# A graph network with attention: scores of all eight graphs taken from the projections in place

### Which function is being tuned?

```
for l in range(2):                                   # graph layers
    m_left, m_right = h @ W_left[l].T, h @ W_right[l].T
    u = (h @ m_left.T) * triu(adj) + (h @ m_right.T) * tril(adj, -1)     # over sqrt(384)
    att = exp(u) * adj, each row divided by its sum
    h = relu(layer_norm(att @ (h @ W_lin[l].T + b_lin[l])) * ln_a[l] + ln_b[l])
x = layernorm(x + h)
q, k, v = x @ Wq.T, x @ Wk.T, x @ Wv.T + bv          # each as 12 heads of 32
a = softmax(q k^T / sqrt(384) + adj)                 # rows that are all zero are masked
x = layernorm(x + (a v) @ Wo.T + bo)
```

### What does the change do?

Only the timetable is changed. The five "stack" steps (graphs 0 to 4) leave it; each "s" becomes "direct" and each "scores0" to "scores2" becomes "direct_scores0" to "direct_scores2", at the same place in the list. The set STACKED, which is read from the timetable, becomes empty, and all eight graphs run the code that graphs 5 to 7 ran before. All other steps keep their order. The core of the diff, cut to the places of the list that differ:

```diff
...
-4:m0_1 3:var_sum 2:aggr_sum 4:m_hi0_0 3:root_sum 0:stack 2:var_sum 2:root_sum 4:m_lo0_0 2:shift_sum 3:shift_sum 3:x1
...
-3:xT_lo 5:u0 6:m_hi0_0 6:m_lo0_0 6:m0_1 5:mask0 5:side0 5:exp0 1:stack 5:att0 4:u0 6:m_hi0_1 6:m_lo0_1 0:s 4:mask0 1:v
-0:scores0 0:max0 0:scores1 0:probs0 5:ctx0 2:qk0 0:max1 0:scores2 0:probs1 0:min 2:qk1 4:edge_bias 2:qk_hi0 0:max2
...
+5:side0 5:exp0 5:att0 4:u0 6:m_hi0_1 6:m_lo0_1 0:direct 4:mask0 1:v 0:direct_scores0 0:max0 0:direct_scores1 0:probs0
...
+0:p_scale0 5:scale0 1:direct 5:shift_ctx0 2:qk_lo1 5:norm0 6:lin0 4:att0 2:qk_hi2 0:p_scale1 1:direct_scores0 2:qk_lo2
+0:p_scale2 0:pT0 1:direct_scores1 0:pT1 0:p_copy0 5:zT 1:direct_scores2 0:pT2 0:p_copy1 0:p_copy2 1:max2 1:max1 4:ctx0
...
+4:relu 7:side0 6:att0 0:y 2:direct_scores0 7:exp0 1:p_scale2 4:h_hi 6:ctx0 4:h_lo 7:lin0 2:max0 7:att0 2:probs0
+6:bn_ctx0 6:aggr_ctx0 2:direct_scores1 6:root_ctx0 4:lin1 2:max1 7:lin_bias0 2:probs1 2:direct_scores2 4:m1_0
...
+4:m_lo1_2 2:p_scale0 1:pT0 6:relu 3:direct_scores0 7:zT 4:u1 2:p_scale1 7:relu 3:max0 3:direct_scores1 1:pT1 2:p_scale2
+5:u1 1:p_copy0 3:direct_scores2 1:p_copy1 7:h_hi 7:edge_bias 1:pT2 3:probs0 5:mask1 2:pT0 5:side1 2:pT1 4:mask1 2:pT2
...
-7:xT_hi 4:stack 6:xT 7:xT_lo 5:direct 5:v_bias 6:residual 6:xT_hi 6:xT_lo 6:qk0 5:direct_scores0 5:max0
...
-6:qk_hi2 5:max2 5:nonzero 5:probs2 5:live 6:qk_lo2 4:s 7:v_bias 6:direct 4:scores0 4:max0 4:scores1 4:probs0 6:v
...
+6:qk_hi2 5:max2 5:nonzero 5:probs2 5:live 6:qk_lo2 4:direct 7:v_bias 6:direct 4:direct_scores0 4:max0 4:direct_scores1
...
```

More of the change, by code:

```diff
@@ L39 @@
 0:m_lo0_1 0:load_w4 0:w_hi5 1:masks 0:lin0 0:m_hi0_2 0:w_lo5 0:load_adj 1:edge_bias 3:load_xT 1:lin0 0:w_hi4 0:m_lo0_2
[L40 to L58, removed]
@@ L59 @@
-0:qk2 3:gain 0:qk_hi1 2:sum 0:qk_lo1 2:bn_sum 6:load_x 4:m0_0 3:sum 0:qk_hi2 3:bn_sum 0:qk_lo2 7:load_x 3:aggr_sum
-4:m0_1 3:var_sum 2:aggr_sum 4:m_hi0_0 3:root_sum 0:stack 2:var_sum 2:root_sum 4:m_lo0_0 2:shift_sum 3:shift_sum 3:x1
-4:m0_2 2:x1 4:m_hi0_1 4:m_lo0_1 2:xT 4:m_hi0_2 3:xT 2:residual 6:m0_0 2:xT_hi 4:m_lo0_2 3:xT_hi 2:xT_lo 3:residual
-3:xT_lo 5:u0 6:m_hi0_0 6:m_lo0_0 6:m0_1 5:mask0 5:side0 5:exp0 1:stack 5:att0 4:u0 6:m_hi0_1 6:m_lo0_1 0:s 4:mask0 1:v
-0:scores0 0:max0 0:scores1 0:probs0 5:ctx0 2:qk0 0:max1 0:scores2 0:probs1 0:min 2:qk1 4:edge_bias 2:qk_hi0 0:max2
@@ L64 @@
[L64 to L88, removed]
@@ L89 @@
-6:bn_sum 7:x1 2:store 6:aggr_sum 6:var_sum 4:qk_lo1 6:root_sum 7:xT 6:shift_sum 4:qk_hi2 5:v 7:residual 6:x1 4:qk_lo2
-7:xT_hi 4:stack 6:xT 7:xT_lo 5:direct 5:v_bias 6:residual 6:xT_hi 6:xT_lo 6:qk0 5:direct_scores0 5:max0
-5:direct_scores1 5:probs0 6:qk1 5:max1 5:direct_scores2 6:qk_hi0 5:min 5:probs1 6:qk2 6:qk_lo0 6:qk_hi1 6:qk_lo1 7:v
-6:qk_hi2 5:max2 5:nonzero 5:probs2 5:live 6:qk_lo2 4:s 7:v_bias 6:direct 4:scores0 4:max0 4:scores1 4:probs0 6:v
-4:max1 4:scores2 4:probs1 4:max2 5:inverse 4:nonzero 5:prob_scale 6:direct_scores0 5:p_scale0 6:direct_scores1
@@ L94 @@
[L94 to L102, removed]
+2:load_x 0:lin_bias0 0:masks 2:load_xT 0:edge_bias 0:w_lo4 3:x_hi 1:u0 0:load_w8 3:x_lo 0:u0 2:x_hi 1:lin_bias0 1:mask0
@@ new lines @@
+2:x_lo 0:load_w3 3:lin0 1:side0 0:mask0 1:exp0 0:side0 0:w_hi8 1:att0 1:ctx0 0:load_w7 3:lin_bias0 0:exp0 2:m0_0 0:att0
+1:bn_ctx0 0:w_hi3 1:aggr_ctx0 3:load_x 0:w_lo8 1:root_ctx0 3:load_adj 0:ctx0 0:w_hi7 1:spread0 2:load_adj 0:w_lo3 2:m0_1
+2:m_hi0_0 1:load_x 3:masks 3:edge_bias 0:bn_ctx0 2:edge_bias 2:masks 0:aggr_ctx0 0:w_lo7 2:m0_2 0:load_w6 2:m_hi0_1
+0:root_ctx0 0:spread0 0:scale0 0:shift_ctx0 2:m_lo0_1 0:norm0 2:lin0 2:m_lo0_0 2:m_hi0_2 0:w_hi6 2:m_lo0_2 0:zT 1:scale0
+1:shift_ctx0 3:u0 2:lin_bias0 0:relu 0:w_lo6 1:norm0 0:h_hi 1:zT 2:u0 0:h_lo 1:relu 3:mask0 0:load_w9 3:side0 0:lin1
@@ new lines @@
+2:mask0 3:exp0 3:att0 2:side0 1:h_hi 4:load_xT 2:exp0 3:ctx0 2:att0 0:lin_bias1 2:ctx0 0:w_hi9 1:h_lo 3:bn_ctx0 0:m1_0
+0:w_lo9 5:load_xT 3:aggr_ctx0 2:bn_ctx0 3:root_ctx0 0:m1_1 0:m_hi1_0 3:spread0 2:aggr_ctx0 2:root_ctx0 0:m_lo1_0
+2:spread0 2:scale0 2:shift_ctx0 3:scale0 0:m1_2 3:shift_ctx0 0:m_hi1_1 3:norm0 0:m_lo1_1 2:norm0 3:zT 0:m_hi1_2 2:zT
+1:lin1 3:relu 0:m_lo1_2 2:relu 3:h_hi 0:u1 3:h_lo 1:lin_bias1 1:u1 4:x_hi 0:mask1 0:side1 4:x_lo 3:lin1 7:load_xT 2:h_hi
+0:exp1 5:x_hi 0:att1 1:mask1 5:x_lo 1:side1 2:h_lo 0:ctx1 1:exp1 4:load_adj 3:lin_bias1 2:m1_0 0:bn_ctx1 6:load_xT
@@ new lines @@
+0:aggr_ctx1 1:att1 0:root_ctx1 4:masks 0:spread1 0:scale1 1:ctx1 0:shift_ctx1 5:load_adj 0:norm1 2:m1_1 1:bn_ctx1
+2:m_hi1_0 0:gain 1:aggr_ctx1 2:m_lo1_0 2:m1_2 2:m_hi1_1 5:masks 0:sum 0:bn_sum 1:root_ctx1 0:aggr_sum 0:var_sum 2:lin1
+1:spread1 4:load_x 0:root_sum 2:m_hi1_2 1:scale1 1:shift_ctx1 2:m_lo1_1 1:norm1 0:shift_sum 2:m_lo1_2 0:x1 1:gain
+2:lin_bias1 2:u1 0:xT 6:x_hi 2:mask1 3:u1 0:residual 1:sum 0:xT_hi 0:xT_lo 4:lin0 6:x_lo 7:x_hi 3:mask1 2:side1 5:load_x
+1:bn_sum 2:exp1 7:x_lo 2:att1 0:v 3:side1 1:aggr_sum 3:exp1 1:var_sum 4:lin_bias0 1:root_sum 3:att1 6:load_adj
@@ new lines @@
+1:shift_sum 2:ctx1 1:x1 0:v_bias 3:ctx1 2:bn_ctx1 7:load_adj 1:xT 6:masks 3:bn_ctx1 5:lin0 1:xT_hi 3:aggr_ctx1
+1:residual 1:xT_lo 2:aggr_ctx1 0:qk0 5:lin_bias0 2:root_ctx1 3:root_ctx1 2:spread1 2:scale1 7:masks 2:shift_ctx1
+3:spread1 2:norm1 3:scale1 3:shift_ctx1 0:qk1 3:norm1 2:gain 0:qk_hi0 0:qk_lo0 0:qk2 3:gain 0:qk_hi1 2:sum 0:qk_lo1
+2:bn_sum 6:load_x 4:m0_0 3:sum 0:qk_hi2 3:bn_sum 0:qk_lo2 7:load_x 3:aggr_sum 4:m0_1 3:var_sum 2:aggr_sum 4:m_hi0_0
+3:root_sum 2:var_sum 2:root_sum 4:m_lo0_0 2:shift_sum 3:shift_sum 3:x1 4:m0_2 2:x1 4:m_hi0_1 4:m_lo0_1 2:xT 4:m_hi0_2
@@ new lines @@
+3:xT 2:residual 6:m0_0 2:xT_hi 4:m_lo0_2 3:xT_hi 2:xT_lo 3:residual 3:xT_lo 5:u0 6:m_hi0_0 6:m_lo0_0 6:m0_1 5:mask0
+5:side0 5:exp0 5:att0 4:u0 6:m_hi0_1 6:m_lo0_1 0:direct 4:mask0 1:v 0:direct_scores0 0:max0 0:direct_scores1 0:probs0
+5:ctx0 2:qk0 0:max1 0:direct_scores2 0:probs1 0:min 2:qk1 4:edge_bias 2:qk_hi0 0:max2 0:nonzero 0:live 0:probs2
+5:bn_ctx0 4:side0 2:qk2 5:aggr_ctx0 1:v_bias 5:root_ctx0 2:qk_lo0 4:exp0 2:qk_hi1 0:inverse 0:prob_scale 5:spread0
+0:p_scale0 5:scale0 1:direct 5:shift_ctx0 2:qk_lo1 5:norm0 6:lin0 4:att0 2:qk_hi2 0:p_scale1 1:direct_scores0 2:qk_lo2
@@ new lines @@
+0:p_scale2 0:pT0 1:direct_scores1 0:pT1 0:p_copy0 5:zT 1:direct_scores2 0:pT2 0:p_copy1 0:p_copy2 1:max2 1:max1 4:ctx0
+1:max0 5:edge_bias 1:nonzero 6:lin_bias0 1:probs0 6:m0_2 1:min 5:relu 3:v 1:live 4:bn_ctx0 6:m_hi0_2 5:h_hi 1:probs1
+5:h_lo 0:oT 4:aggr_ctx0 6:m_lo0_2 4:root_ctx0 5:lin1 4:spread0 0:o_hi 4:scale0 1:probs2 4:shift_ctx0 0:o_lo 3:v_bias
+6:u0 5:lin_bias1 4:norm0 1:inverse 7:u0 1:prob_scale 6:mask0 1:p_scale0 6:side0 4:zT 6:exp0 7:mask0 2:direct 1:p_scale1
+4:relu 7:side0 6:att0 0:y 2:direct_scores0 7:exp0 1:p_scale2 4:h_hi 6:ctx0 4:h_lo 7:lin0 2:max0 7:att0 2:probs0
@@ new lines @@
+6:bn_ctx0 6:aggr_ctx0 2:direct_scores1 6:root_ctx0 4:lin1 2:max1 7:lin_bias0 2:probs1 2:direct_scores2 4:m1_0
+4:lin_bias1 6:edge_bias 2:max2 0:add 2:probs2 0:bn_out 7:ctx0 0:aggr_out 0:var_out 2:nonzero 6:spread0 4:m1_1 0:root_out
+4:m_hi1_0 6:scale0 7:bn_ctx0 4:m_lo1_0 7:aggr_ctx0 6:shift_ctx0 0:shift_out 2:min 7:root_ctx0 6:norm0 4:m1_2 4:m_hi1_1
+0:result 7:spread0 4:m_lo1_1 6:zT 7:scale0 4:m_hi1_2 7:shift_ctx0 2:live 3:direct 2:inverse 0:store 2:prob_scale 7:norm0
+4:m_lo1_2 2:p_scale0 1:pT0 6:relu 3:direct_scores0 7:zT 4:u1 2:p_scale1 7:relu 3:max0 3:direct_scores1 1:pT1 2:p_scale2
@@ new lines @@
+5:u1 1:p_copy0 3:direct_scores2 1:p_copy1 7:h_hi 7:edge_bias 1:pT2 3:probs0 5:mask1 2:pT0 5:side1 2:pT1 4:mask1 2:pT2
+4:side1 3:min 4:exp1 2:v 5:exp1 1:p_copy2 2:p_copy0 1:oT 2:p_copy1 5:att1 4:att1 3:max2 7:h_lo 2:p_copy2 5:ctx1 3:max1
+3:nonzero 3:probs1 3:live 7:lin1 6:h_hi 5:bn_ctx1 5:aggr_ctx1 6:h_lo 5:root_ctx1 3:probs2 4:ctx1 7:lin_bias1 6:m1_0
+5:spread1 4:bn_ctx1 5:scale1 1:o_hi 5:shift_ctx1 4:aggr_ctx1 3:inverse 5:norm1 4:root_ctx1 3:prob_scale 1:o_lo
+3:p_scale0 6:lin1 4:spread1 4:scale1 6:m_hi1_0 4:shift_ctx1 2:v_bias 4:norm1 3:p_scale1 6:m_lo1_0 3:pT0 6:lin_bias1 1:y
@@ new lines @@
+4:gain 3:p_copy0 6:m1_1 1:add 5:gain 1:bn_out 1:aggr_out 4:sum 6:m1_2 1:var_out 4:bn_sum 6:m_hi1_1 3:p_scale2 5:sum
+6:m_lo1_1 1:root_out 5:bn_sum 3:pT1 6:m_hi1_2 5:aggr_sum 3:pT2 4:aggr_sum 4:var_sum 3:p_copy1 5:var_sum 6:m_lo1_2 2:oT
+4:root_sum 3:p_copy2 5:root_sum 1:shift_out 4:shift_sum 7:u1 4:x1 5:shift_sum 1:result 4:xT 7:mask1 3:oT 2:o_hi
+4:residual 4:xT_hi 7:side1 2:o_lo 7:exp1 6:u1 3:o_hi 7:att1 1:store 4:xT_lo 3:o_lo 7:ctx1 6:mask1 3:y 5:x1 6:side1
+7:bn_ctx1 6:exp1 6:att1 7:aggr_ctx1 5:xT 7:root_ctx1 3:add 6:ctx1 5:xT_hi 5:residual 3:bn_out 2:y 6:bn_ctx1 3:aggr_out
@@ new lines @@
+7:spread1 6:aggr_ctx1 3:var_out 7:scale1 3:root_out 7:shift_ctx1 4:v 5:xT_lo 7:norm1 6:root_ctx1 3:shift_out 2:add
+3:result 7:gain 6:spread1 6:scale1 6:shift_ctx1 4:qk0 2:bn_out 6:norm1 4:v_bias 3:store 2:aggr_out 2:var_out 2:root_out
+7:sum 6:gain 4:qk1 7:bn_sum 4:qk_hi0 7:aggr_sum 7:var_sum 2:shift_out 4:qk_lo0 2:result 7:root_sum 6:sum 4:qk2 4:qk_hi1
```

(14 more changed lines are left out.)

### What does the profiler show before the change?

One profiled execution on the slowest core, in us unless ns is written; L12 is line 12 of the kernel. 1 busy time (PEld: TensorE's weight loads), 2 busy tenths in 40 slices (PEclk: granted clock), 3 DMA queues, 4 the chain that ended last, 5 costly groups with the idle time before them and its releaser, 6 DMA issues.

```text
span 222.6 us, 5031 instructions; the slowest of 8 cores (218.9 to 222.6 us)
## 1 busy us (share of the span) xinstructions
PE 192.0 (86%) x1648; PEld 144.1 (65%) x1648; DVE 171.5 (77%) x621; ACT 128.3 (58%) x367; POOL 86.2 (39%) x116
## 2 busy tenths in 40 slices
PE   5529999699999999999989999989899698647990
PEld 5427777477786488878856688568568484424850
DVE  0234887976968958579999999989888898996363
ACT  2351754846436342648695778953444476999633
POOL 2111446001388594301405015168367400557401
PEclk9956999999999999999999999999999999696799
DMA  5989595140211203222033200000101130000012
GB/s 135 256 269 279 150 292 165 33 148 0 67 56 35 85 1 84 70 71 66 18 74 73 53 31 8 3 1 0 38 2 46 43 84 11 0 0 3 1 38 106
DMA packets 14361, 16.12 MB, mean 72 GB/s; under 512 B 1920, under 2 KB 12928, under 8 KB 14208
## 3 DMA queue, kind: packets, MB, share of 16 engines
q1 hardware_dynamic: 14336, 15.80, 25.1%
HBM read 11.28 MB, written 1.57 MB: 58 GB/s over the span
## 4 chain that ended last, share of the span: by engine, by line
DVE 36%; PE 22%; DMA 12%; POOL 11%; issue 7%; ACT 6%; SPq 4%; ACTq 0%; POOLq 0%; DVEq 0%
PE psum L421 16%; DVE scores_or_probsT L876 7%; DMA input_or_hT<-xT_dram 5%; DVE minimum L892 4%; PE psum L555 3%; POOL z L1007 3%; SPq L383 3%; POOL z L1004 3%; DMA adj_T<-adjT_dram 3%; DMA stacked_or_probs<-weights_dram 2%; DVE ln_shift L826 2%; DVE sidesT_lo L742 2%; DVE w_lo L725 2%; ACT z L646 2%; DVE lin L760 2%
## 5 line engine op out<-in xcount | busy, mean ns | idle before, releaser
L421 PE MATMUL psum<-actT_hi,w_hi 128*128 128x256 f16 x144 | 40.6, 282 | 6.9 <-POOL actT_lo L983 6.7
L680 ACT ACTIVATE stacked_or_probs<-scores_or_probsT,minus_max 128x128 f32<-128x128 f32 x96 | 37.2, 391 | 9.7 <-DVE minus_max L885 8.9
L421 PE MATMUL psum<-actT_lo,w_hi 128*128 128x256 f16 x144 | 40.6, 282 | 0.0
L421 PE MATMUL psum<-actT_hi,w_lo 128*128 128x256 f16 x144 | 40.5, 281 | 0.0
L1021 POOL TENSOR_TENSOR stacked_or_probs<-stacked_or_probs,prob_scale 128x512 f32<-128x512 f32 x24 | 24.5, 1044 | 24.1 <-DVE prob_scale L922 23.3
L989 POOL TENSOR_TENSOR root<-moments,half_power 128x1 f32<-128x1 f32 x16 | 10.0, 626 | 50.7 <-DVE moments L797 50.7
L608 ACT ACTIVATE sidesT_hi<-psum 128x512 f16<-128x512 f32 x24 | 14.1, 591 | 17.9 <-PE psum L421 17.9
L742 DVE TENSOR_TENSOR sidesT_lo<-psum,sidesT_hi 128x512 f16<-128x512 f32 x24 | 16.2, 683 | 8.7 <-ACT sidesT_hi L608 8.7
L555 PE MATMUL psum<-ident,stacked_or_probs 128*128 128x128 f32 x96 | 16.1, 310 | 7.1 <-POOL stacked_or_probs L1021 5.3
L876 DVE CUSTOM_DVE_ANT_0 scores_or_probsT<-psum,edge_bias 128x128 f32<-128x128 f32 x96 | 21.8, 283 | 0.3 <-PE psum L527 0.3
L421 PEld LDWEIGHTS psum<-actT_hi,w_hi 128*128 128x128 f16 x144 | 14.6, 101 | 11.5 <-issue 6.9
(11 more groups left out here) (103 smaller groups left out, 518.0 us busy)
## 6 DMA issues: line engine op xcount, KB each, us to landing
stacked_or_probs<-weights_dram SPq DMA_DIRECT2D x7, 576.0 KB, 5.7
stacked_or_probs<-qkT SPq DMA_DIRECT2D x60, 48.0 KB, 2.0
scores_or_probsT<-weights_dram SPq DMA_DIRECT2D x3, 576.0 KB, 6.7
input_or_hT<-xT_dram SPq DMA_DIRECT2D x8, 192.0 KB, 5.6
x_nat<-x_dram SPq DMA_DIRECT2D x8, 192.0 KB, 3.5
out_dram<-x SPq DMA_DIRECT2D x8, 192.0 KB, 1.9
row<-rows_dram SPq DMA_DIRECT2D x1, 1152.0 KB, 10.8
adj_nat<-adj_dram SPq DMA_DIRECT2D x8, 64.0 KB, 3.4
```

The lines of the kernel that those rows point to most:

```text
L421: last = pe.matmul(to, lhs(lh, t), rhs(rh, t), start=(t == 0 and k == 0), stop=(t == HC - 1 and k == 2))
L680: last = act.activation(probs[s][:, h, :], scores_or_probsT[s][:, h, :], ACT.Exp, bias=minus_max[s][:, h:h + 1], accum_out=row_sum[s][:, h ...
```

### How fast was the old version?

| what | before |
|---|---|
| time, median of 3 runs | 226.2 us (225.89 to 242.41) |
| span of the profiled execution, slowest core | 222.6 us (cores 218.9 to 222.6) |
| TensorE, VectorE, ScalarE, GpSimd busy | 86%, 77%, 58%, 39% |
| 97 to 120 us: TensorE, VectorE busy | 22.37 and 22.26 of 23 us |
| 120 to 140 us: TensorE, VectorE busy | 19.13 and 19.61 of 20 us |
| 140 to 170 us: TensorE, VectorE busy | 28.49 and 26.86 of 30 us |
| 200 to 222.6 us: TensorE, VectorE busy | 15.03 and 11.48 of 22.6 us |
| chain of waits: VectorE, TensorE, DMA, GpSimd | 36%, 22%, 12%, 11% |
| copies into the stacked operands | 60 of 48 KB, 2.0 us each to landing |

### What was predicted before the run?

From 97 us on, TensorE and VectorE were both taken as nearly full, so a delay on either soon reaches the end. 226.2 - 0.8 removed + 1.5 added gave about 226.9 us, range 225.0 to 229.2.

### Did it help?

The edit cost 1.4% of the run time.

The changed kernel took 228.74 us (median of 4 runs, 227.73 to 230.46) against 226.04 us of the kernel before (median of 4). The ratio is 1.014, with a 95% interval of 1.0084 to 1.0196: about 3 us slower (2.7 us between the two medians), beyond doubt, though less than 2%. Runs in which some of the cores were disturbed, as in the one of before at 242.41 us, count in the medians and stay out of every ratio.

A forecast was written before the change was run, and what follows sets the result against it.

The forecast's parts named there:

- Removed: the wait for a copy and TensorE's shorter matmuls, 0.8 us: Scores of graphs 0 to 4: 0.47 us copy wait gone, matmuls 0.16 us shorter a graph; 0.8 us at best.
- Added: three waits of about 1.5 us on TensorE: Graph 0's last transpose, graph 4's first layer-1 projection and graph 5's u wait for banks held until a last score.
- I count 0.5 us for each wait, 1.5 us in all.: Charge to the end for TensorE's three bank waits of about 1.5 us, later readers absorbing part of each.
- The strongest way to the other side: VectorE's queue absorbs the bank waits entirely, TensorE's saving and the missing copy count in full: 225.0 us; no separate chance given.

### Why was the prediction right about the cause and too low in the size?

**The main cause.** The 32-row matmuls put a graph's scores into four of the eight banks and free none before the last of its twelve reductions. Steps whose fills come eight places later in the ring, and so need these banks, then stand still although their operands are ready. Two runs show it from both sides: with the same 32-row matmuls and no copies, but each bank given back as soon as its heads are reduced, the kernel took 226.29 us (0.9987 of before, interval 0.9959 to 1.0016); with the copies and 96-row matmuls of before, but a fourth bank taken and all four held, it took 229.92 us (1.0179, interval 1.0115 to 1.0242). In its profile VectorE loses 2.96 us against the kernel before between two instructions around 107 and 148 us, as much as in the changed kernel; with the banks given back early it loses 0.22 us there. The 32-row form itself and the missing copies cost nothing that the first of these runs could show.

The Trainium skill says of this in "TensorEngine Tiling (Array Packing)", section "Gotcha 1: PSUM Pressure", that row tiling raises the pressure on PSUM, since different row tiles write to different banks. The kernel here agrees in that its four row groups take four banks where the 96-row form takes three; taking the fourth and holding all of them cost 1.8% in the run with the 96-row matmuls. Whether two row groups could share a bank was not tried.

**Removed: the wait for a copy and TensorE's shorter matmuls, 0.8 us.** About right, as far as the runs can tell. TensorE's matmuls for the scores of a graph now span 0.68 us instead of 0.84 (where a projection follows, it starts 0.61 us after their start instead of 0.68, so the gain of 0.16 us a graph was counted high), and the wait of 0.47 us for graph 4's copy is gone. Two pairs of runs differ in the form of the scores while both take four banks. Held to the last score, the form with the copies took 229.92 us and the changed kernel 228.74; given back early, 226.82 and 226.29. So the removal is worth some 0.5 to 1.2 us, but the runs of each kernel scatter more widely than that. VectorE's lag behind the kernel before fell by 0.27 us from 148 us to graph 4's first score, and by 0.35 us more until 210 us.

**Added: three waits of about 1.5 us on TensorE.** The three steps were the right ones, but only one wait had the size. The projection of layer 1 of graph 4 waited 1.53 us, u of graph 5 0.78 and the last transpose of graph 0 0.62, together 2.9 us instead of 4.5. The transpose's wait was short because TensorE reached it late, after a wait of 1.30 us that was not in the prediction: with a fourth bank, graph 6's layer-0 projection meets the bank of graph 5's context, which is free only once ScalarE has normalised it. That could be read from the bank order too: it is not a score's bank that is late here, it is that every fill now falls on another reader's bank. All four together came to 4.2 us; that this is near the 4.5 is luck. Nor is the fourth wait where the loss lies: in the two kernels that had it alone, 1.2 and 0.8 us long (the changed kernel and the kernel before, each with four banks given back early), VectorE lost only 0.22 and 0.24 us between 107 and 148 us.

**"I count 0.5 us for each wait, 1.5 us in all."** This charge of half a microsecond to the end for each of the three waits is the term that was mis-sized. VectorE, whose instructions are in the same order in both kernels, fell 2.96 us behind between 107 and 148 us, in steps of 0.88, 0.87, 0.90 and 0.31; with the bank and its holding put alone into the kernel before, the time rose by 3.9 us (226.07 to 229.92). The prediction had let later readers absorb two thirds of each wait. They did not: the first wait for a score came through ScalarE, whose copy out of PSUM and relu were late, as 0.8 us of idle before the cast of graph 5, the second as 0.61 us of idle before graph 7's statistics, the third as 0.86 us before the mask of graph 5's u. For that mask the full step can be added up. The last score ended at 137.39 us in the kernel before; in the changed one u starts 0.06 us after that score's end and the mask 1.26 us after u's start (140.21 to 141.47), which puts the mask at 138.7 instead of 137.79, 0.9 us later, as measured. The prediction took 1 us from u to the mask, got 0.6 us, and then counted 0.5 for each of the three.

**The sum.** 226.2 - 0.8 + 1.5 gave 226.9 us. With what the profile shows, 3.0 us lost and 0.6 given back, it is 226.2 + 2.3 = 228.5, and the kernel took 228.74. The range (225.0 to 229.2) held it; the forecast was a loss of 0.7 us, a quarter of the measured 2.7.

**The strongest way to the other side**, a VectorE queue that absorbs the waits entirely, did not happen. VectorE was busy 41.9 of 43 us from 97 to 140 us in the kernel before, and of the 4.2 us of waits on TensorE 2.96 us became its own lag. A queue can absorb a wait: it took nearly all of the 1.2 us of graph 6's projection in the kernel that gave its banks back early. What decides is how far ahead of its reader the waiting step had been, not how full the reader's engine is; that is argued from these few waits, and no run varied it by itself.

### What carries over to other kernels?

When a form of an operation takes one more buffer of a ring and gives all of them back together, list which fill lands on which reader for every fill behind it, not only for the ones behind the buffers held: here a projection waited 1.30 us for a reader that has nothing to do with the change. Then price each wait at its reader and not as a share of the wait: take the time at which the buffer comes free, add the stretch from the fill to its reader as the trace has it, and compare with the reader's old start. For the mask here that gives the 0.9 us that were measured, and a wait of 1.2 us cost VectorE some 0.2 us elsewhere. And before giving up the new form, look at the order in which its results are read: reading bank by bank, so that each is freed as it empties, took the whole loss back here (226.29 us against 228.74) with the same matmuls.
